# Second batch's queries, the scores and attention of the first tiles, placed among the last batch's projections

## What was changed

The loop over batches 1 to 3 on TensorE becomes one over 1 and 2; the last batch's round is written out, and into it are placed the queries of batch 1, the scores of tiles 0 and 1, the queries of batch 2, the turned probabilities of tiles 0 and 1 and their product with the values, and the scores of tiles 2 and 3. The scores of tiles 0 and 1 go to banks 4 and 5. VectorE and ScalarE take their work in an order that goes with this: on VectorE the second norm's statistics of a batch stand behind the copy of the next batch's turned rows, in all rounds, and the next but one batch's first statistics stand ahead of the query norm. The number of products, copies and sums is the same.

```diff
...
         bk_spread = view(7168, DC, P)
         wk_plain, wq_plain, w_qk, bk_wq = w1["w_k"], w1["w_q"], w1["w_q"], w1["w_k"][:, 0, :]
-        products = view(6144, QT, D)
         row_tile = view(0, 2, D)
         rowT = view(512, DC, P)
...
         s_added = sem("rows_added")
         block = ctx.enter_context(nc.Block())
+        def scores_bank(g):
+            return bank[4 + g] if g < 2 else bank[g % 2]
         def chunked(w):
             return w.rearrange("(c p) n -> p c n", p=P)
...
             tanh(0)
             for t in range(1, B):
                 copy_turned(xn0T[:, 0, :], 0, s_x0T, 2 * t + 1, s_x0Ta)
+                if t + 1 == B:
+                    query_bias(B - 3)
                 silu_u(t)
+                if t + 1 == B:
+                    break
                 copy_turned(xn1T[:, 0, :], 0, s_x1T, 2 * t - 1, s_x1Ta)
                 tanh(t)
                 if t == 1:
                     act.wait_ge(s_ac, 1)
-                query_bias(t - 1)
+                    query_bias(0)
             def fill(pair, par):
...
             def exp(g, par):
                 act.wait_ge(s_ntop, g + 1)
-                nc.scalar.activation(prob[:, par, :], bank[par][:, :], ACT.Exp, bias=neg_top[:, par:par + 1],
+                nc.scalar.activation(prob[:, par, :], scores_bank(g)[:, :], ACT.Exp, bias=neg_top[:, par:par + 1],
                                      scale=SCALE, accum_out=row_sum[:, par:par + 1]).then_inc(s_exp, 1)
             def probs_copy(g, par):
...
             fill(0, 0)
             fill(0, 1)
-            copy_turned(xn1T[:, 0, :], 2, s_x1T, 2 * B - 1, s_x1Ta)
+            copy_turned(xn1T[:, 0, :], 0, s_x1T, 2 * B - 3, s_x1Ta)
+            tanh(B - 1)
             exp(0, 0)
-            query_bias(B - 1, at=6)
-            fill(1, 0)
+            query_bias(B - 2)
             probs_copy(0, 0)
             exp(1, 1)
+            fill(1, 0)
             fill(1, 1)
+            exp(2, 0)
+            copy_turned(xn1T[:, 0, :], 6, s_x1T, 2 * B - 1, s_x1Ta)
             probs_copy(1, 1)
-            exp(2, 0)
             fill(2, 0)
             act.wait_ge(s_shw, 16 * 3)
             for i in range(2):
                 nc.scalar.activation(sh_high[:, i, :], sh_gu[:, i, :], ACT.Copy).then_inc(s_swh, 1)
+            exp(3, 1)
+            fill(2, 1)
+            query_bias(B - 1, at=6)
+            probs_copy(2, 0)
             row_copy(0)
+            row_copy(1)
             def feat_split(t):
                 nc.scalar.activation(feat_high[:, :, :], qT_featT[t][:, :, :], ACT.Copy).then_inc(s_fh, 1)
-            for g in range(2, NT - 2):
+            for g in range(3, NT - 2):
                 probs_copy(g, g % 2)
                 exp(g + 1, (g + 1) % 2)
                 row_copy(g - 1)
...
                 dve.wait_ge(s_st1, 2 * t + 2)
                 norm_moments(QT, st1, mv1, s_mv1, s_ve1, t)
-            def constant(g):
+            def constant(g, products=view(6144, QT, D)):
                 dve.wait_ge(s_xn1, g // QT + 1)
                 if g >= QT:
                     dve.wait_ge(s_c, g - QT + 1)
...
             for t in range(1, B):
                 more = t + 1 < B
                 copy_turned(xn0T[:, 1, :], 1, s_x0T, 2 * t + 2, s_x0Tv)
-                if t == 1:
-                    second_stats(0)
+                if not more:
+                    dve.wait_ge(s_bw, 1)
+                    dve.wait_ge(s_ac, 1)
+                    constant(0, view(0, QT, D))
+                    constant(1, view(0, QT, D))
+                second_stats(t - 1)
+                if more:
+                    dve.wait_ge(s_x[t + 1], 16)
+                    norm_stats(batch_tiles(x, t + 1), st0, s_st0)
+                else:
+                    constant(2, view(0, QT, D))
+                    constant(3, view(0, QT, D))
                 query_norm(t - 1)
                 if more:
                     value(t + 1, 0)
-                    dve.wait_ge(s_x[t + 1], 16)
-                    norm_stats(batch_tiles(x, t + 1), st0, s_st0)
                 sum_h(t, 0)
                 if more:
                     dve.wait_ge(s_st0, t + 2)
...
                 if more:
                     first_norm(t + 1)
                     value(t + 1, 1)
-                copy_turned(xn1T[:, 1, :], 1, s_x1T, 2 * t, s_x1Tv)
-                sum_z(t)
-                second_stats(t)
-            dve.wait_ge(s_bw, 1)
-            dve.wait_ge(s_ac, 1)
-            for g in range(QT):
-                constant(g)
+                    copy_turned(xn1T[:, 1, :], 1, s_x1T, 2 * t, s_x1Tv)
+                    sum_z(t)
             def softmax_front(pair, par, last):
...
                 dve.wait_ge(s_fill, g + 1)
                 if last is not None:
                     inverse(g - 1, last)
-                nc.vector.tensor_tensor_reduce(bank[par][:, :], bank[par][:, :], mask_fill[:, par, :], 1.0, LOWEST,
+                masked = scores_bank(g)[:, :]
+                nc.vector.tensor_tensor_reduce(masked, masked, mask_fill[:, par, :], 1.0, LOWEST,
                                                ALU.add, ALU.max, top[:, par:par + 1]).then_inc(s_top, 1)
                 dve.wait_ge(s_top, g + 1)
                 nc.vector.tensor_scalar(neg_top[:, par:par + 1], top[:, par:par + 1], -SCALE, None,
...
                 if 2 * pair + par + QT < NT:
                     constant(2 * pair + par + QT)
+            softmax_front(0, 0, None)
+            copy_turned(xn1T[:, 1, :], 1, s_x1T, 2 * B - 2, s_x1Tv)
+            sum_z(B - 1)
+            second_stats(B - 1)
             query_norm(B - 1)
-            softmax_front(0, 0, None)
-            copy_turned(xn1T[:, 1, :], 3, s_x1T, 2 * B, s_x1Tv)
             softmax_front(0, 1, 0)
             def shared_weights_rest(i):
...
                 nc.vector.tensor_tensor(feat_rest[t][:, :, :], qT_featT[t][:, :, :],
                                         feat_high[:, :, :], ALU.subtract).then_inc(s_fr, 1)
-            attend(0, 0, False)
+            residual(0, 0, False)
+            copy_turned(xn1T[:, 1, :], 7, s_x1T, 2 * B, s_x1Tv)
+            softmax_front(1, 0, 1)
+            normalised(0, 0, False)
+            constant(QT)
             attend(0, 1, False)
             shared_weights_rest(0)
             shared_weights_rest(1)
...
             def input_product(t):
                 pe.wait_ge(s_x0Ta, t + 1)
                 pe.wait_ge(s_x0Tv, t + 1)
-                if t >= 2:
-                    pe.wait_ge(s_q, 2 * t - 2)
+                if t == B - 2:
+                    pe.wait_ge(s_q, DC)
                 for m in range(DC):
+                    if t == B - 1:
+                        pe.wait_ge(s_q, DC + m + 1)
                     sum_over(bank[2 + m][:, :], [(cols(w1["w_in"], c, m), xn0T[:, c, :]) for c in range(DC)]).then_inc(s_up, 1)
             def value(t, half):
...
             pe.wait_ge(s_ctx[1], 16)
             value(1, 0)
             value(1, 1)
-            for t in range(1, B):
+            for t in range(1, B - 1):
                 first_turn(t)
-                if t + 1 < B:
-                    pe.wait_ge(s_ctx[t + 1], 16)
-                    value(t + 1, 0)
+                pe.wait_ge(s_ctx[t + 1], 16)
+                value(t + 1, 0)
                 input_product(t)
-                if t + 1 < B:
-                    value(t + 1, 1)
+                value(t + 1, 1)
                 query_turn(t - 1)
                 out_product(t)
-                query(t - 1)
+                if t == 1:
+                    query(0)
             def scores(g):
                 b, q = g // QT, g % QT
-                sum_over(bank[g % 2][:, :], [(cols(qT_featT[b], c, q), ctxT[b][:, c, :]) for c in range(DC)]).then_inc(s_sc, 1)
+                sum_over(scores_bank(g)[:, :], [(cols(qT_featT[b], c, q), ctxT[b][:, c, :]) for c in range(DC)]).then_inc(s_sc, 1)
             def probs_turn(g, par):
                 pe.wait_ge(s_exp, g + 1)
...
                 if g >= 1:
                     row_turn(g - 1, (g - 1) % 2, g >= 2)
+            first_turn(B - 1)
+            query(B - 3)
+            input_product(B - 1)
+            pe.wait_ge(s_v, 2 * B - 1)
             scores(0)
+            query_turn(B - 2)
+            out_product(B - 1)
+            query(B - 2)
+            pe.wait_ge(s_v, 2 * B)
             scores(1)
+            pe.wait_ge(s_q, 2 * B - 3)
+            probs_turn(0, 0)
+            scores(2)
+            pv(0, 0, 0)
+            pe.wait_ge(s_z, 2 * B)
+            query_turn(B - 1, at=6)
             pe.wait_ge(s_q, 2 * B - 2)
-            query_turn(B - 1, at=2)
-            pe.wait_ge(s_z, 2 * B)
+            probs_turn(1, 1)
+            scores(3)
+            pv(1, 0, 1)
             query(B - 1, at=6)
-            for g in range(NT):
-                if g == 1:
-                    pe.wait_ge(s_q, 2 * B)
+            probs_turn(2, 0)
+            scores(4)
+            pe.wait_ge(s_q, 2 * B)
+            row_turn(0, 0, False)
```

(4 more changed lines are left out.)

## What the kernel has to compute

```python
def layer(x, ctx, mask, ...):
    u = silu(layernorm(x) @ W_in.T + b_in)            # (4, 512, 256)
    gamma = sigmoid(weight)                           # h: decaying sum of u along the BATCH axis,
    h[b] = (1 - gamma) * h[b - 1] + gamma * u[b]      # which the reference writes as an FFT product
    x = x + tanh(h @ W_out.T + b_out)
    Q = layernorm(x) @ Wq.T + bq;  K = ctx @ Wk.T + bk;  V = ctx @ Wv.T + bv
    w = softmax(where(mask, -1e9, Q @ K.T / sqrt(256)))   # 512 x 512 for each of 4 batches
    x = x + w @ V
    n = layernorm(x)
    # shared expert, and 8 routed experts of which each token takes 2 (sigmoid scores, weighted)
    return x + shared(n) + routed(n)
```

## Where the time went without the edit

| | before |
|---|---|
| median of 3 runs | 451.08 us (450.92 to 452.42) |
| the profiled execution's own time | 450.89 us |
| its span in the trace | 449.1 us |
| PE busy | 423.4 us, 94% |
| DVE busy | 238.7 us, 53% |
| ACT busy | 153.0 us, 34% |
| POOL busy | 132.2 us, 29% |
| granted TensorE clock, mean | 0.992 |

### One profiled run, no edit

One profiled execution on the slowest core, in us unless ns is written; L12 is line 12 of the kernel. 1 busy time (PEld: TensorE's weight loads), 2 busy tenths in 40 slices (PEclk: granted clock), 3 DMA queues, 4 the chain that ended last, 5 costly groups with the idle time before them and its releaser, 6 DMA issues.

```text
span 449.1 us, 6769 instructions
## 1 busy us (share of the span) xinstructions
PE 423.4 (94%) x2000; PEld 335.1 (75%) x2001; DVE 238.7 (53%) x642; ACT 153.0 (34%) x289; POOL 132.2 (29%) x126
## 2 busy tenths in 40 slices
PE   3998999899999999999999999999999999999991
PEld 3786755567777778787878888888888888888870
DVE  4477765398777748439573544333444333444340
ACT  3112334565555561514243322223222223222220
POOL 3032333011110102788700432223322223322232
PEclk9999999999999999999999999999999999999996
DMA  7999520000000091525564333233233333233222
GB/s 235 384 326 271 192 95 0 20 12 18 13 18 6 1 351 37 189 84 169 194 194 172 48 51 56 48 50 57 48 51 55 47 52 54 47 51 54 35 25 23
DMA packets 37272, 43.04 MB, mean 96 GB/s; under 512 B 3329, under 2 KB 30593, under 8 KB 37249
## 3 DMA queue, kind: packets, MB, share of 16 engines
q1 hardware_dynamic: 29952, 33.39, 24.0%
q0 software_dynamic: 7152, 9.34, 12.8%
q10 hardware_dynamic: 144, 0.00, 0.0%
HBM read 26.14 MB, written 16.59 MB: 95 GB/s over the span
## 4 chain that ended last, share of the span: by engine, by line
PE 59%; issue 20%; POOL 10%; DVE 6%; DMA 2%; ACT 2%; POOLq 1%; SPq 0%; DVEq 0%
PE bank L1037 50%; POOL slot_in L440 8%; PE bank L1312 4%; PE bank L1291 2%; PE bank L1219 2%; PE bank L1044 1%; POOL rs L405 1%; DVE st L645 1%; DMA x<-in_x 1%; DMA slot_in<-rows_all,slot 1%; ACT L567 1%; DVE work L682 0%; DVE work L846 0%; DMA work<-slot_in 0%; DVE work L658 0%
## 5 line engine op out<-in xcount | busy, mean ns | idle before, releaser
L450 POOL DMA_INDIRECT out<-work,index x39 | 61.9, 1586 | 155.7 <-ACT work L609 153.2
L1037 PE MATMUL bank<-ew_down,work 128*128 x312 | 73.8, 379 | 0.9 <-DVE work L995 0.9
L995 DVE COPY work<-bank 128x512 f32<-128x512 f32 x39 | 27.0, 691 | 85.5 <-PE bank L1312 85.5
L1037 PE MATMUL bank<-ew_high,row_high 128*128 x156 | 71.7, 460 | 0.0
L1037 PEld LDWEIGHTS bank<-ew_down,work 128*128 128x128 f32 x312 | 59.0, 189 | 10.6 <-issue 1.1
L1037 PE MATMUL bank<-ew_high,row_rest 128*128 x156 | 61.9, 396 | 0.0
L1037 PE MATMUL bank<-ew_rest,row_high 128*128 x156 | 61.5, 394 | 0.0
L609 ACT ACTIVATE work<-bank,work 128x256 f32<-128x256 f32 x39 | 18.5, 474 | 115.8 <-PE bank L1037 106.8
L405 POOL TENSOR_TENSOR rs<-mv,minus_half 128x1 f32<-128x1 f32 (+1 forms) x24 | 17.9, 747 | 107.6 <-DVE mv L653 107.6
L440 POOL DMA_INDIRECT slot_in<-rows_all,slot x32 | 39.4, 1232 | 26.1 <-DVE rows_all L913 16.7
L991 DVE TENSOR_TENSOR work<-work,bank 128x512 f32<-128x512 f32 x39 | 26.8, 687 | 19.3 <-PE bank L1037 19.3
(11 more groups left out here) (163 smaller groups left out, 655.7 us busy)
## 6 DMA issues: line engine op xcount, KB each, us to landing
slot_in<-pad_row SPq DMA_DIRECT2D x1, 5031.0 KB, 28.4
work<-slot_in SPq DMA_DIRECT2D x39, 129.0 KB, 2.1
ew_gu<-in_gate_w SPq DMA_DIRECT2D x8, 512.0 KB, 8.7
ew_gu<-in_up_w SPq DMA_DIRECT2D x8, 512.0 KB, 9.4
ew_down<-in_down_w SPq DMA_DIRECT2D x8, 512.0 KB, 4.4
x<-in_x SPq DMA_DIRECT2D x4, 512.0 KB, 7.9
out<-x SPq DMA_DIRECT2D x4, 512.0 KB, 3.3
ctx_late<-in_ctxT SPq DMA_DIRECT2D x3, 512.0 KB, 8.4
```

What stands on the lines that cost most here:

```text
L450: nc.gpsimd.indirect_dma_start(out=sums, out_offset=bass.IndirectOffsetOnAxis(ap=index[:, r:r + 1], axis=0), in_=ex_y[:, r % 2, :], in_off ...
L995: nc.vector.tensor_copy(ex_hidT, bank[5][:, :].rearrange("p (a b) -> p a b", a=IC)).then_inc(s_ehTc, 1)
L1037: ins = mm(dst, lhsT, rhs, start=(n == 0), stop=(n == len(pairs) - 1))
```

## A guess before measuring

TensorE, busy nearly throughout, was taken as the limit, only its gaps winnable. Written terms summed to -0.5 us, step by step with pipeline drains to -1.3 us; forecast 449.9 us, range 448.6 to 451.5.

## On the chip

Change in run time: -0.52%.

| | before | after |
|---|---|---|
| median | 451.35 us (7 runs, 450.92 to 452.42) | 449.10 us (7 runs, 448.58 to 450.08) |
| ratio after to before | | 0.9948, 95% interval 0.9935 to 0.9961 |
| the profiled execution's own time | 450.89 us | 448.74 us |
| its span in the trace | 449.1 us | 446.9 us |
| mean granted clock | 0.992 | 0.992 |

The change makes the kernel faster by 0.52%, 2.3 us. Run once more beside the kernel before it came to 0.9937 (0.9921 to 0.9952), which is told under the experiments.

What follows compares the result with a forecast made beforehand.

Steps and rivals of the forecast that it cites:

- The terms that the prediction wrote down: TensorE's gaps over the changed rounds: -0.9 - 3.3 + 0.7 + 2.3 + 0.7 = -0.5 us.
- step-by-step figure: The same changes laid out step by step, with pipeline drains that go along with removed gaps: -1.3 us.
- The loop's first round, with batch 1's out product: TensorE's 1.18 us wait for VectorE's sum h shrinks; h ready about 1 us earlier, TensorE gains about 0.9 us.
- The second round, with batch 2's out product: VectorE's second statistics, between copy and sums, delay batch 2's out product about 0.5 us and the turn behind 0.2 us.
- The last round's old stops: Batch 1's queries and tile 0's scores cover copies, sums and last norm; all 3.3 us of old TensorE gaps go.
- The new stop at tile 1: At tile 1's product with the values, ScalarE's copy comes late: about 5.3 us against 3.1 us of work, gap 2.3 us.
- The lateness behind it: After tile 1's product, the last query bias and tile 2's copy come late by 0.7 us together.
- The way to slower: ScalarE's strict order around the first exponentials, table load included, delays tiles 1 to 3 by 3 us more: 452.6 us.

## Review

### Why the prediction came out as it did

The prediction was 449.9 us, 1.2 us under the 451.08 measured before, with a chance of 0.42 for faster and 0.45 for the same. The kernel took 449.1 us, 2.3 us (0.52%) less than the kernel before in the same series. The direction and the mechanism (stops of TensorE go, one comes) were right; the forecast gain was about half of the measured one. The terms that the prediction wrote down add up to 0.5 us less only; the 1.2 came from a step-by-step figure of 1.3 whose steps it does not give, so that the time came out near owes something to luck.

**The main cause** is stops of TensorE. It is busy for 423 us in both kernels and runs its list in order, so the time is its work and its stops. Comparing start to start in the two traces with what the same step takes where nothing waits, stops cost 5.85 us before and 3.35 us after, in the stage from batch 1's turn to tile 3's: 2.50 us less, and the span fell by 2.2.

| stop of TensorE | before, us | after, us |
|---|---|---|
| ahead of batch 1's out product | 1.35 | 0.12 |
| ahead of batch 2's out product and the turn behind it | 0 | 0.14 |
| ahead of batch 3's input product | 0.99 | 0 |
| ahead of batch 3's out product | 0.86 | 0 |
| ahead of batch 3's query turn and query | 1.65 | 0 |
| ahead of tile 1's product with the values | 0 | 2.15 |
| ahead of tile 0's row turn or routing, and of tile 2's product | 1.00 | 0.94 |

The rows of TensorE's timeline before that the first column is worked out from, columns as above (batch 1's out product starts at 39.21):

```profile
36.99 1.04 PE L1044 MATMUL bank<-ident,ew_gu 128*128 128x128 f32 x8
...
61.81 1.04 PE L1044 MATMUL bank<-ident,work 128*128 128x128 f32 x8
63.67 3.67 PE L1037 MATMUL bank<-work,early 128*128 128x512 f32 x8 [0.83 <-DVE work L678]
67.18 1.04 PE L1044 MATMUL bank<-ident,ew_gu 128*128 128x128 f32 x8
68.91 3.72 PE L1037 MATMUL bank<-early,work 128*128 128x256 f32 x16 [0.69 <-DVE work L682]
...
75.90 3.60 PE L1037 MATMUL bank<-early,qT_featT 128*128 128x512 f32 x8
79.91 1.06 PE L1044 MATMUL bank<-ident,ew_gu 128*128 128x128 f32 x8 [0.41 <-DVE ew_gu L658]
81.85 3.67 PE L1037 MATMUL bank<-work,early 128*128 128x512 f32 x8 [0.88 <-DVE work L678]
...
93.78 1.88 PE L1037 MATMUL bank<-ctx_late,qT_featT 128*128 128x512 f32 x4
96.11 0.61 PE L1037 MATMUL bank<-router,work 128*128 128x8 f32 x4 [0.45 <-ACT work L525]
96.87 1.99 PE L1037 MATMUL bank<-ew_gu,work 128*128 128x256 f32 x8
...
98.92 0.60 PE L1148 MATMUL bank<-ident,work 128*128 128x128 f32 x4
```

Where nothing waits, the next work starts 0.87 us behind a turn of eight pieces, 3.43 behind eight products of 512 columns, 1.72 behind four, and 0.36 behind a routing product.

**The loop's first round, with batch 1's out product (predicted 0.9 us gained): right, somewhat small.** VectorE now computes the next statistics while GpSimd computes a root, for which it waited 1.13 us before, so the sum h that batch 1's out product needs is ready when the turn ends. Moved alone in the kernel before, these statistics took 1.23 us off the stage and 0.9 us off the time; with them put back in a kernel without the large stop at tile 1 the stage took 1.25 us more.

**The second round, with batch 2's out product (predicted 0.7 us lost): this is one of the steps that failed.** The prediction had VectorE's longer list delay batch 2's out product by 0.5 us and the turn behind it by 0.2. The two together lost 0.14 us: the list from the copy at 46.67 to the end of the sum at 54.28 us was just short enough: TensorE could have started the product at 54.23 at the earliest and started it at 54.34. The lengths of the rows in that list add up to 8.1 us, the list takes 7.6, as neighbouring rows overlap by up to 0.1 us. That the predicted 0.5 us came from adding lengths fits this; the prediction does not show its working here.

**The last round's old stops (predicted: all 3.3 us of idle time go): right, but undersized.** All go. But each was worth more than its idle time. The turn ahead of the input product, idle for 0.83 us behind it, cost 0.99 us more than such a turn does in a stream. The six old stops had 4.44 us in brackets and cost 5.85, because the last product before a stop no longer overlaps the next one's begin: a turn of 1.04 us with the next work 0.87 us behind it becomes the full length and the idle time. And behind tile 0's routing the next product started 0.76 us later instead of 0.36, with no bracket; why is not shown. The four stops of the last round that go and the one ahead of tile 0's routing cost 4.5 us, where the prediction took off 3.3 and came to a sum of -0.5 us; its step-by-step figure of -1.3 us added 0.8 of the missing 1.2. This is the largest of the mis-sized terms. With batch 1's queries put back in front of the turn, 0.83 us of idle time returned there at once and tile 1's product came 1.82 us later. The other placed products were not put back one by one; that each covers its stop is read from the two traces.

**The new stop at tile 1 (predicted 2.3 us idle, where its own 5.3 less 3.1 us give 2.2): right.** It measured 1.98 us idle, 2.15 with what goes along. With ScalarE's copy of tile 1's probabilities placed ahead of tile 2's exponential it went, and the kernel took 447.1 us, ratio 0.9891 against 0.9937 to 0.9948: the change as made gives back about half of what it wins. The lateness behind it, predicted as 0.7 us, is the 0.94 us of the last row, about what the kernel before lost there in another way.

**The way to slower was not taken, and a nearer one was missed.** The prediction named ScalarE's first exponentials and their table load of 1.28 us. The load is there (73.29 to 74.57 us) and delays nothing, as TensorE has the queries of batch 2 to do. "ScalarE: Activation LUTs" in the Trainium skill, under What ACT_TABLE_LOAD costs, gives about 1283 ns for the load itself and about 2.66 us for a whole switch of tables; the trace agrees with the first and shows 1.31 us for the second. What could have taken about half of the gain is the clock: behind a stop of the same 1.98 us the granted clock was 0.5 over some 3 to 4 us in two kernels that differ from the changed one in a single move, and this cost 1.2 us of the stage in one and 1.4 in the other. The second, with batch 1's queries put back, was as slow as the kernel before (ratio 1.0004), the other 1.8 us of its loss being stops. The changed kernel showed no such fall in its two traces, and the mean clocks of its thirteen runs, 0.991 to 0.995, give no sign of one. Whether the moment of the stop or the chip decides this was not settled; the prediction did not weigh that a 2 us stop has this risk.

### What to carry to other kernels

Where one engine is busy for nearly the whole stage and a change only moves work, list its stops and count each by the distance between starts, not by its bracket: here 4.44 us of brackets were 5.85 us of time. A product without dependencies belongs between a turn and the product that needs the turn's copies, and on the helping engines the copy that the full engine waits for next belongs ahead of one that itself waits: one such ScalarE copy, two places too late, cost 2.1 us. An undo that costs more than its own wait is to be read by starts in two parts, up to the next large stop and behind it, and the second part looked at for the clock: with batch 1's queries put back, 3.2 us were 1.8 us of stops and 1.4 us of clock.

### What the runs showed of the hardware

- The granted clock of TensorE fell from 1.00 to 0.50 behind an idle time of 1.98 us, ahead of which TensorE had worked with hardly a stop, in the traces of two kernels, the changed one with batch 2's statistics put back in the first round and the changed one with batch 1's queries put back; the mean clocks (0.988 to 0.990 in ten of eleven and nine of twelve runs) suggest the same for most of their runs. It fell about 0.5 us after TensorE had gone on, and from 92 us on it was 1.00 again. Products of 256 columns took 3.20 us for eight instead of 1.99 meanwhile. The idle time ended at 86.93 and 88.03 us of the span in these two. Behind the same idle time in the changed kernel, which ended at 85.93 and 86.02 us in its two traces, it stayed at 1.00. The Trainium skill says in "TensorE: Matmul & The Clock Gate", under What's actually happening, that two levels are to be seen, 1.2 and 2.4 GHz, chosen by how busy the engine has been. The trace agrees: the 0.50 is the first of these, and the values between, such as 0.76, are means over a stretch in which it changed.
- The stops of 0.4 to 1.2 us between 30 and 100 us moved the clock in none of the traces.
- At the start of the span the clock shown is not enough: the first turn of eight pieces took 1.97 us where later ones take 1.04, and the eight products of 256 columns behind it 2.38 to 3.62 us where later ones take 1.89, all at a granted clock shown as 1.00. The lengths of these eight differ from trace to trace, ahead of all work that the change moves.
- The switch from tanh to exp on ScalarE took 1.31 us in all in the changed kernel, from the end of the tanh at 73.28 us to the start of the exponential at 74.59.
